# First 512 tokens: sixteen plain gathers into separate buffers, with the sums on VectorE

### What does this kernel compute?

```python
# tokens: 2 x 2048, table of 4 x 1025 rows of 1024 floats, all arithmetic in f32
logits = b
for k in range(order):                       # order = 4
    logits = logits + Wt[k][x[..., k]]       # h: four table rows and a bias per token
...
h = h + attention(layernorm(h), w_qkv, b_qkv, w_o, b_o)   # 32 heads of 32, 8 key heads, rotary, causal
h = h + ffn(layernorm(h), ...)                            # 1024 x 1024 with a low-rank update
```

### What was edited?

For chunk 0, table 0 is gathered into `hbuf` as before, and tables 1 to 3 are gathered without addition into eleven lent buffers of 128 x 1024 (one is used twice). They lie in space that is empty then: the room of the first Fourier pieces, the low part of x, the rotation's outputs, the tile `hbuf[:, 1, 3]` and the rotary table. VectorE adds the parts. Tile 0's sums stand between the weight splits 6 and 7. The rotary table is loaded after the four stores of h, and the order of VectorE and TensorE in the first chunk is changed. Chunks 1 to 7 are gathered as before.

```diff
+        with ExitStack() as early:
+            room = [early.enter_context(nc.sbuf_tensor(f"part{k}", [P, D], F32))[:] for k in range(2)]
         sb("four_room", [P, FOUR_EARLY * D], F32)
...
+        with ExitStack() as early:
+            under_x_lo = [early.enter_context(nc.sbuf_tensor(f"part{k}", [P, D], F32))[:] for k in range(6, 10)]
         x_lo = sb("x_lo", [P, DC, CT], F32R)
...
+        with ExitStack() as early:
+            room += [early.enter_context(nc.sbuf_tensor(f"part{k}", [P, D], F32))[:] for k in range(2, 5)]
+        room.append(hbuf[:, 1, TPC - 1, :])
+        room += under_x_lo
+        room.append(tab[:].rearrange("p s t -> p (s t)"))
+        parts = [room[0:3], room[3:6], room[6:9], room[9:11] + room[0:1]]
...
-            sp.dma_start(tab[:], rope[0]).then_inc(tab_loaded, 16)
...
             for t in range(TPC):
                 store_h(0, t)
+            sp.dma_start(tab[:], rope[0]).then_inc(tab_loaded, 16)
...
                 if k == 0 and m == 1:
                     pool.wait_ge(w_lo_done, DC)
+                    if t == TPC - 1:
+                        pool.wait_ge(added, 2 * (ORDER - 1))
...
-            for m in range(CHUNKS):
+            def gather_part(t, k):
+
+                if (t, k) == (TPC - 1, ORDER - 1):
+                    pool.wait_ge(added, 1)
+                nc.gpsimd.indirect_dma_start(
+                    parts[t][k - 1], None, tables[k],
+                    bass.IndirectOffsetOnAxis(ap=idx[:, 0, t * ORDER + k:t * ORDER + k + 1], axis=0),
+                    compute_op=ALU.bypass).then_inc(gathered[t], 16)
+
+            for t in range(TPC):
+                gather(0, t, 0)
+                for k in range(1, ORDER):
+                    gather_part(t, k)
+            for m in range(1, CHUNKS):
...
+            def add_parts(t):
+
+                step = Steps(dve, added, t * (ORDER - 1))
+                dve.wait_ge(gathered[t], 16 * ORDER)
+                for part in parts[t]:
+                    step.do(nc.vector.tensor_tensor(hbuf[:, 0, t, :], hbuf[:, 0, t, :], part, ALU.add))
...
                                         ALU.subtract).then_inc(w_lo_done, 1)
+                if c == DC - 2:
+                    add_parts(0)
...
-            for t in range(0, TPC, 2):
+            layer_norm(0, 0)
+            for t in range(1, 3):
+                add_parts(t)
                 layer_norm(0, t)
-                layer_norm(0, t + 1)
-                x_low(0, t)
-                x_low(0, t + 1)
+            add_parts(3)
+            x_low(0, 0)
+            x_low(0, 1)
+            layer_norm(0, 3)
+            x_low(0, 2)
+            x_low(0, 3)
...
             pe.wait_ge(w_lo_done, DC)
+            transpose(0, 2)
             values(0, 0)
+            transpose(0, 3)
             values(0, 1)
-            transpose(0, 2)
-            transpose(0, 3)
```

More of the change, by code:

```diff
@@ L195, in part_a @@
         gathered = [sem(f"gathered{t}") for t in range(TPC)]
+        added = sem("added")
         h_ready, h_stored = sem("h_ready"), [sem(f"h_stored{t}") for t in range(TPC)]
```

### What did one profiled run look like?

One profiled execution on the slowest core, in us unless ns is written; L12 is line 12 of the kernel. 1 busy time (PEld: TensorE's weight loads), 2 busy tenths in 40 slices (PEclk: granted clock), 3 DMA queues, 4 the chain that ended last, 5 costly groups with the idle time before them and its releaser, 6 DMA issues. The chain is left out here.

```text
span 3369.4 us, 59196 instructions
## 1 busy us (share of the span) xinstructions
PE 3236.2 (96%) x23824; PEld 2288.1 (68%) x23824; DVE 2391.3 (71%) x4362; ACT 1423.1 (42%) x1679; POOL 2245.7 (67%) x1033
## 2 busy tenths in 40 slices
PE   1899999999999999999999999999999899999999
PEld 1778888846666666666666666666665688888887
DVE  3667777678888888888888888888883544444443
ACT  2222222235665666666566656656656200100110
POOL 3443330049999999999999999999998222332331
PEclk8999999989999999999999999999999999999999
DMA  9999994561221222122122212212221343433342
GB/s 240 242 253 230 233 234 147 147 198 42 68 63 38 63 65 59 43 73 63 43 58 66 54 43 69 57 43 55 60 57 35 120 95 96 93 86 100 92 90 63
DMA packets 248270, 335.04 MB, mean 99 GB/s; under 512 B 64371, under 2 KB 153715, under 8 KB 247995
## 3 DMA queue, kind: packets, MB, share of 16 engines
q1 hardware_dynamic: 229562, 264.13, 29.0%
q0 software_dynamic: 18432, 67.12, 9.3%
HBM read 227.73 MB, written 101.71 MB: 98 GB/s over the span
## 5 line engine op out<-in xcount | busy, mean ns | idle before, releaser
L932 ACT ACTIVATE probs<-st_ps 128x1024 f32<-128x1024 f32 (+1 forms) x1152 | 1066.5, 974 | 673.4 <-PE st_ps L1097 447.2
L984 DVE TENSOR_REDUCE mpart<-mx_ps 128x1 f32<-128x512 f32 (+2 forms) x1728 | 1092.0, 683 | 196.8 <-PE mx_ps L1058 132.3
L1058 PE MATMUL mx_ps<-k_max,qs 96*128 96x512 f32 (+3 forms) x2560 | 844.2, 399 | 9.8 <-DVE mpart L984 3.2
L1097 PE MATMUL st_ps<-qs,k_score 98*128 98x512 f32 (+1 forms) x2304 | 668.3, 390 | 0.0
L1058 PEld LDWEIGHTS mx_ps<-k_max,qs 96*128 96x128 f32 x2560 | 438.8, 190 | 315.5 <-DVE mpart L984 162.3
L901 POOL TENSOR_TENSOR sums<-sums,probs 128x1024 f32<-128x1024 f32 x252 | 607.4, 2410 | 20.5 <-ACT probs L932 0.8
L899 POOL TENSOR_TENSOR sums<-probs 128x1024 f32<-128x1024 f32 x252 | 601.4, 2386 | 17.4 <-ACT probs L932 12.9
L1113 PE MATMUL od_ps<-probs,vs 128*32 128x256 f32 (+1 forms) x9216 | 589.4, 373 | 1.4 <-ACT od_sb L939 1.4
L907 POOL TENSOR_TENSOR sums<-sums,probs 128x1024 f32<-128x1024 f32 (+1 forms) x252 | 531.4, 2109 | 19.8
L1097 PEld LDWEIGHTS st_ps<-qs,k_score 98*128 98x128 f32 x2304 | 421.0, 190 | 99.2 <-ACT probs L932 24.0
L1301 POOL TENSOR_TENSOR h<-h,bb 128x1024 f32<-128x1024 f32 x32 | 104.2, 3257 | 509.5 <-DVE xn_c L1375 509.5
(11 more groups left out here) (117 smaller groups left out, 3991.4 us busy)
## 6 DMA issues: line engine op xcount, KB each, us to landing
qs<-q_hi_scratch SPq DMA_DIRECT2D x128, 256.0 KB, 4.7
h_scratch<-hbuf SPq DMA_DIRECT2D x32, 512.0 KB, 4.4
q_hi_scratch<-rot_hi SPq DMA_DIRECT2D x64, 256.0 KB
q_lo_scratch<-rot_lo SPq DMA_DIRECT2D x64, 256.0 KB
qs<-q_lo_scratch SPq DMA_DIRECT2D x64, 256.0 KB, 5.9
o_scratch<-od_sb SPq DMA_DIRECT2D x128, 128.0 KB
o_in<-o_scratch SPq DMA_DIRECT2D x32, 512.0 KB, 4.9
o_in<-recip_scratch SPq DMA_DIRECT2D x128, 128.0 KB, 8.0
```

The costliest lines, as they stand in the source:

```text
L932: nc.scalar.activation(probs[:, n % SLOTS, half, :, lo:QW], st_ps[:, half, :, lo:QW], ACT.Exp, scale=float(HD) ** -0.5).then_inc(exp_done, 1)
L984: nc.vector.tensor_reduce(mpart[:, rows, kc], scored, AX, ALU.max).then_inc(max_done, 1)
L1058: mm = nc.tensor.matmul(out[:, j], qs[c][0:K_ROWS, h, t * P:(t + 1) * P], k_max[0:K_ROWS, kc * CT:kc * CT + w], start=j == 0, stop=late or ...
L1097: mm = nc.tensor.matmul(out[:, :, lo:QW], k_score[0:M_ROW + 2, kt * P:(kt + 1) * P], qs[c // 2][0:M_ROW + 2, h:h + 2, at + lo:at + QW], st ...
```

### What were the times without the change?

| | before |
|---|---|
| median of 3 runs | 3376.62 us (3371.54 to 3381.6) |
| profiled execution, its own time | 3371.2 us |
| span in the profile | 3369.4 us |
| TensorE matmul busy | 3236.2 us (96%) |
| VectorE busy | 2391.3 us (71%) |
| GpSimd busy | 2245.7 us (67%) |
| ScalarE busy | 1423.1 us (42%) |
| indirect DMAs (L291) | 128, 194.8 us busy on GpSimd |
| mean granted TensorE clock | 0.988 |

### What happened to the run time?

The kernel needs nearly the same time, 0.43% less.

| | before | with the change |
|---|---|---|
| median, runs | 3375.6 us, 6 (3371.54 to 3381.6) | 3360.74 us, 6 (3356.38 to 3364.98) |
| ratio, 95% interval | | 0.9957 (0.9944 to 0.9969) |
| profiled execution, its own time | 3371.2 us | 3361.32 us |
| span in the profile | 3369.4 us | 3359.5 us |

The account below looks back on a forecast made before the run. Gathers, not TensorE, set the start; with the change VectorE's twelve additions bound it. Some 5 us at the start plus 3 to 4 behind it, about 9: 3376.6 - 9 = 3368 us, 8 in 10 between 3356 and 3379.

Parts of the forecast that it names:

- the start: First 512 tokens, up to the query and key products: chain ends at about 79 to 80 us, some 5 us sooner.
- The transfers that add move little: Start-up gathers: adding transfers move 162 GB/s at DMA share 0.95, plain loads and plain gathers 411 GB/s at 1.02.
- The last weight piece at about 40 us, then 36.7 us of chain: VectorE at the start: last weight split about 40 us against 34.3, then additions, statistics, low parts, last tile: 77 us.
- The products follow without a gap: TensorE's query and key products follow VectorE's chain directly, so all of the some 5 us is on the path.
- Twelve additions of 1.22 us now bound the start: VectorE in the first 512 tokens: twelve added additions of about 1.22 us, 14.6 us, now bound the start.
- The next chunk's gathers start some 25 us sooner, and 3 to 4 us come back behind the start: Tokens 512 to 1023: earlier gathers, twelve adding transfers gone; 3 to 4 of TensorE's 9.5 idle us (120 to 200) return.
- The way to a slower kernel: Start: gathers delay weights over 15 us, last split near 55, chain ends near 95, about 3387 us; slower by over 0.3%: 0.09.

### Why the size was off and the direction right

The forecast was 3368 us, 9 us faster, with a range of 3356 to 3379; measured were 3360.74 us against 3375.6. The side and the range held; the gain was undersized, 9 us against 14.9 (interval 10 to 19). Term by term, from two traces of each kernel: the start was forecast 5 us sooner and came 9.8 sooner, 3 to 4 us were to come back behind it and 2.0 did, and about 3 us of the medians lie in no stage. The term that failed is the start.

**The main cause.** Twelve gathers that add in the DMA became plain gathers that nobody waits for, and VectorE adds instead. With that, the first query product was passed on at 83.1 and 81.9 us (two traces) instead of 92.1 and 92.7, and the last product of the projection part came at 655.5 and 653.2 us instead of 666.5 and 665.8: on average 9.8 us at the start and 11.9 us at the end of that part. With the gathers plain but put back into the old dependent rounds, the first product came at 88.0 and the last at 658.3 us: 4.4 of the 9.8 us, and 7.8 of the 11.9, are there without the other half of the change. So, by this one trace, about two thirds of the gain of that part come with the plain transfer, and the last third (4 us) with issuing all sixteen without waiting. Within the two thirds lies the new order of VectorE's and TensorE's work, which that kernel kept; it was worth 2 to 3 us at the first product and 0 to 2 us at the end of the part when it alone was put back.

**"The transfers that add move little": right, and the larger part of the gain came with it.** Over the same 6 us (34 to 40 us), with the gather queue alone, plain gathers moved 411 GB/s and adding ones 134. The twelve transfers of 0.52 MB are 6.3 MB: by the shares and bytes of those stretches 39 us of the sixteen engines before and 16 now. The DMA share from 215 to 230 us fell from 1.05 to 0.56, so the released time seems to come out at the end of the busy stretch. The Trainium skill, "DMA: Bandwidth & Descriptors", section "Bandwidth", puts the ceiling of the sixteen SBUF ports at 435.2 GB/s; the trace's 411 to 420 at a full share stay below it. The same section says that transfers between HBM and SBUF are bound near 358 GB/s per core, and in a note that this holds with both cores of the HBM domain streaming; this kernel runs on one core, and its trace held 410 for the ten microseconds from 30 to 40, so here the measurement decides.

**"The last weight piece at about 40 us, then 36.7 us of chain": the first term mis-sized.** The piece was split by 37.8 us (38.4 in the second trace), though 3.7 us of additions stood in front of it. The forecast allowed for weights and gathers in each other's way; the engines took both at 414 to 420 GB/s. The chain behind it to the last low part took 38.4 us, against 36.7 plus 2 to 3 for ScalarE's waits for the stores of h. VectorE met no such wait ahead of the last tile, and that tile took 11.7 us instead of 11.4; most of the 1.7 us above 36.7 is one stop of 1.6 us in tile 0's statistics, for ScalarE's first standard deviation. So the last low part was forecast for 79 to 80 us and came at 76.2 (75.9 in the second trace): 3 to 4 us of the missing gain.

**"The products follow without a gap": wrong by 1.3 us, and TensorE's clock more than made up for it.** The first query product on TensorE, before:

```profile
84.64 0.50 PE L493 MATMUL qk_ps<-x_hi,w_hi 128*128 128x512 f32 x1 [2.36 <-DVE x_lo L414]
```

and with the change:

```profile
77.31 0.28 PE L546 MATMUL v_ps<-w_hi,x_lo 128*128 128x256 f32 x1
77.43 0.40 PE L533 MATMUL qk_ps<-x_hi,w_hi 128*128 128x512 f32 x1
```

Before, it began as soon as the last low part was done (84.59). With the change TensorE was still at a value product of tile 1 when the last low part ended at 76.17, and began 1.3 us later (0.4 in the second trace). From there the product was passed on after 5.67 us instead of 7.42, in both traces of each kernel. The granted clock in that stretch, kernel before:

```profile
84.00:88.00 4.00, 3.36 (x10) 2.62 (x11) 1.25 (x3) 0.00 (x0) 1.75 (x2) 0.69 0.87 137
88.00:92.00 4.00, 4.00 (x17) 3.26 (x16) 0.00 (x0) 0.00 (x0) 1.54 (x1) 0.88 0.99 195
```

and with the change:

```profile
76.00:80.00 4.00, 4.00 (x26) 3.55 (x25) 0.92 (x3) 0.00 (x0) 2.35 (x2) 1.00 0.58 140
80.00:84.00 4.00, 4.00 (x19) 3.33 (x18) 0.02 (x2) 0.69 (x1) 0.77 (x1) 1.00 0.90 151
```

Before, TensorE had been idle for most of 60 to 80 us (1.60 and 1.51 us busy of each 10) and the grant from 70 to 80 was 0.50, the lower level of 1.2 GHz; with the change it was busy 6.34 and 7.95 us of each 10, and the grant, 0.83 over 70 to 80, was back at 1.00 (2.4 GHz) when the query products began. So the clock gave back 1.75 us.

**"Twelve additions of 1.22 us now bound the start": half right.** They took 1.22 to 1.25 us each, 15 us in all. The Trainium skill, "VectorE: DVE Perf Modes", in the part on the TRN2 errata, gives (N + 151)/0.96 ns for an f32 addition of two tensors, which is 1224 ns for N = 1024; the trace agrees with 1.22 to 1.25. But they are not worth 15 us: with all twelve left out the first product came at 77.3 us, only 4.6 to 5.8 us sooner, and the kernel took 3354.4 us. Then ScalarE waits 11.0 us for the stores of h instead of 6.6 (5.6 in the second trace), and TensorE starts the query products 2.2 us after the last low part, as a value product is still running. Behind VectorE's chain stood a second one of nearly the same length: store of h, normalising in place, transposing, splitting, and TensorE's value products.

**"The next chunk's gathers start some 25 us sooner, and 3 to 4 us come back behind the start": the head start came, the gain was oversized and its source is open.** Those gathers started 29 us sooner (38.6 against 67.5). Behind the start 2.1 and 1.9 us came back by the end of the projection part. One trace does not show the head start as their source: with those gathers held until 62.5 us the third chunk still began at 242.7 and the part ended at 654.6 us. But the ten executions of that kernel had a median of 3366.7 us against 3361.0 for the eleven of the change, so the head start may still be worth some of the 14.9 us. In the stretch named, 120 to 200 us, TensorE was in fact busy less, 66.4 against 70.5 us, although GpSimd issued fewer gathers there, 24 against 29; from 100 to 120 it had issued 8 against 5, at a DMA share of 1.05 against 0.95. The second chunk began only 3.5 us sooner than before (5.9 in the second trace). From 200 to 300 us TensorE was busy more, 94.4 against 91.2. A reading that no run isolates is this: the first two chunks share one nearly saturated stretch of the DMA engines, so that a delay is largely moved within it, and lighter transfers shorten it. With plain gathers in rounds the start gained 4.4 us and the part ended 7.8 us sooner.

**What is left of the 14.9 us.** The projection part explains 11 to 13 us. Attention and the last layers took 2701 to 2707 us in eight traces of six kernels. Their averages, 2705.0 before and 2702.5 with the change, lie 2.5 us apart, less than two traces of one kernel (4.2 and 3.3), so no relation to the change shows. An average saving of 11.9 us is a ratio of 0.9965, inside both measured intervals (0.9944 to 0.9969, and 0.9952 to 0.9987). The remaining 3 us of the medians are not located in any trace; the ratio of the second set of executions, 0.9970, or 10 us, leaves nothing over.

**The new order of VectorE's and TensorE's work** had no term of its own in the forecast. With the order put back and the gathers left as changed, the first product came at 85.3 us instead of 81.9 to 83.1, and the part ended at 655.3 us, within 2 us of the change.

**The way to a slower kernel** was that the sixteen gathers hold back the weight loads by over 15 us, which would have cost some 10 us. It did not come. The last split came 3.4 us later, and 1.9 us later (36.2 against 34.3) with the additions in front of it left out.

### What carries over to other kernels?

Price a DMA that adds by the engine time it takes and not by its bytes: read its rate from a stretch where it runs alone, and ask whether an idle compute engine could do the addition. When such work is moved onto another engine, look for the chain that stands just behind the new critical one (here the store that must land before normalising in place), since it caps both the cost of the move and the gain of doing away with it. In a stretch where the DMA engines are saturated, an earlier start of one stream may only move the wait; count what the stretch has to carry in all, and judge by a mark behind its end.

### What did the runs show that was not expected?

- Plain gathers of 4 KB rows on the software queue ran at 411 GB/s alone and at 414 to 420 GB/s together with the weight loads; with no additions in front of it the last weight split came only 1.9 us later than before.
- A gather that adds took 2.5 times as much engine time per byte as a plain one (6.2 against 2.5 us per MB).
- From TensorE's first record of it, the first query product was passed on after 5.67 us at a granted clock of 1.00, and after 7.42 us in the kernel before at 0.77; value products that kept TensorE busy until then went with the full clock, though one of them delayed the start by 1.3 us.
- Holding the next chunk's gathers back by 24 us let the second chunk begin 9 to 12 us sooner (159.2 against 168.6 and 171.0 us), and in that trace all of it was given back by the third.
- The start repeats within 1.2 us between traces of one kernel, while the attention and output parts vary by 6 us: for a change of 0.4% at the start, the stage marks tell more than the spans.
